# Projecting the next head group's queries and keys one step earlier in a fused attention and FFN kernel

### What is the reference?

```python
q, k, v = x @ Wq, x @ Wk, x @ Wv              # per head: 64, 64, 128 columns
s = clip(x @ Ws, -32, 32)                     # per head: 64 slots
z = cumlogsumexp(s, over tokens)
g = exp(z_before - z); p = exp(s - z)
hk = hk * g + k outer p;   ok = (q / 8) @ hk  # token by token
pv = softmax(ok)
hv = hv * g + p outer v;   o = pv @ hv
o = o * rsqrt(mean(o^2) + eps) * g_norm_weight * silu(x @ Wg)
x = layernorm(x + o @ Wo)
hidden = hadamard(silu(x @ W1.T) * (x @ W3.T))
x = layernorm(x + hidden @ W2.T)
```

### What does the change do?

For groups 1 to 3, the Q and K units are projected in the last step of the group before (steps 3, 7 and 11), between the gate and the output projection, and ScalarE copies them there. The first score products of the group join the stretch of score products at that step's end. The low part of the first KV pack of these groups is made by VectorE, after it has read the gate, with a semaphore of its own; GpSimd makes the other two. K waits for each pack by itself. VectorE takes 1/z chunk by chunk: chunk 0 at the junction, the others at the end of the step before theirs.

```diff
--- before.py
+++ after.py
@@ -117,13 +117,19 @@
     return "QK" if g else "KQ"
 
 
+KEYS_IN_STEP = [NC * g + NC - 1 for g in range(NG - 1)]
+LOW_BY_DVE = [("KV", g, 0) for g in range(1, NG)]
+
+
 def list_units():
     units = []
     for n in range(STEPS):
         g, c = divmod(n, NC)
         if c == 0:
-            units += [(kind, (g, a)) for kind in ("S", *projections(g), "HKV") for a in range(PAIRS)]
+            units += [(kind, (g, a)) for kind in ("S", *("" if g else projections(g)), "HKV") for a in range(PAIRS)]
         units += [("V", n)] + ([("G", n)] if n < LAST else [])
+        if n in KEYS_IN_STEP:
+            units += [(kind, (g + 1, a)) for kind in projections(g + 1) for a in range(PAIRS)]
         if n >= 2:
             units.append(("Y", n - 2))
     units += [("X1", 0), ("Y", STEPS - 2), ("X1", 1), ("Y", STEPS - 1), ("X1", 2), ("X1", 3)]
@@ -212,7 +218,7 @@
 
 def pack_count(*name):
 
-    return PACK_AT[name] + 1 - BY_DVE
+    return sum(pack not in LOW_BY_DVE for pack in PACKS[:PACK_AT[name] + 1]) - BY_DVE
 
 
 SLICE_VISITS = VISITS // W2_SLICES
@@ -343,7 +349,7 @@
         g_hi_ready, g_lo_ready = sem("g_hi_ready"), sem("g_lo_ready")
         unit_done, unit_read_act, unit_read_dve = sem("unit_done"), sem("unit_read_act"), sem("unit_read_dve")
         e_ready, scanned, inverted = sem("e_ready"), sem("scanned"), sem("inverted")
-        ke_done, ke_ready = sem("ke_done"), sem("ke_ready")
+        ke_done, ke_ready, keys_low_ready = sem("ke_done"), sem("ke_ready"), sem("keys_low_ready")
         qk_done, qk_ready = sem("qk_done"), sem("qk_ready")
         rz_done, rz_ready = sem("rz_done"), sem("rz_ready")
         ok_done, okz_ready, max_ready, sub_ready = (sem(n) for n in ("ok_done", "okz_ready", "max_ready", "sub_ready"))
@@ -448,6 +454,8 @@
 
                     if k - STAGES < BY_DVE:
                         sp.wait_ge(first_ready, FIRST_PARTS + k - STAGES + 1)
+                    elif PACKS[k - STAGES] in LOW_BY_DVE:
+                        sp.wait_ge(keys_low_ready, PACKS[k - STAGES][1])
                     else:
                         sp.wait_ge(pack_ready, pack_count(*PACKS[k - STAGES]))
                 buf, arrived, _ = stage_of(name)
@@ -484,6 +492,8 @@
             def split_low(*names):
 
                 for name in names:
+                    if name in LOW_BY_DVE:
+                        continue
                     hi, lo = parts(name)
                     pool.wait_ge(pack_hi_ready, PACK_AT[name] + 1)
                     at = span(name)
@@ -618,6 +628,11 @@
                 act.wait_ge(unit_done, unit_count(kind, which))
                 act.activation(dst, bank[UNIT_AT[kind, which] % 2][:, :], ACT.Copy).then_inc(unit_read_act, 1)
 
+            def copy_projections(g):
+                for kind in projections(g):
+                    for a in range(PAIRS):
+                        copy_unit(kind, (g, a), (qT if kind == "Q" else kT)[:, a, :])
+
             def copy_states(g, a):
 
 
@@ -669,10 +684,9 @@
                 split_high(*EARLY_IN_STEP.get(n, []))
                 if n >= 1:
                     square_o(n - 1)
+                if n == 0:
+                    copy_projections(g)
                 if c == 0:
-                    for kind in projections(g):
-                        for a in range(PAIRS):
-                            copy_unit(kind, (g, a), (qT if kind == "Q" else kT)[:, a, :])
                     for a in range(PAIRS):
                         copy_states(g, a)
                     split_high(*AT_JUNCTION.get(n, []))
@@ -701,6 +715,8 @@
                 split_high(*IN_STEP.get(n, [])[1:])
                 if 2 <= n < LAST:
                     tanh_gate(n)
+                if n in KEYS_IN_STEP:
+                    copy_projections(g + 1)
                 act.wait_ge(pvT_done, n + 1)
                 act.activation(pvT[:, :, :], bk_ok[:, 256:512].rearrange("p (a t) -> p a t", a=PAIRS), ACT.Copy)\
                     .then_inc(pvT_ready, 1)
@@ -841,9 +857,11 @@
                 dve.tensor_tensor_scan(zT[:, a, :], eT[:, a, :], eT[:, a, :], z_pre[:, PAIRS * g + a:PAIRS * g + a + 1],
                                        ALU.add, ALU.max).then_inc(scanned, 1)
 
-            def invert_z(g, a):
-                dve.wait_ge(scanned, PAIRS * g + a + 1)
-                dve.reciprocal(zT[:, a, :], zT[:, a, :]).then_inc(inverted, 1)
+            def invert_z(n):
+                g, c = divmod(n, NC)
+                t = slice(c * P, c * P + P)
+                dve.wait_ge(scanned, PAIRS * (g + 1))
+                dve.reciprocal(zT[:, :, t], zT[:, :, t]).then_inc(inverted, 1)
 
             def first_hk(g):
                 dve.wait_ge(hk_turned, g + 1)
@@ -987,8 +1005,7 @@
                 if n >= 2:
                     o_low(n - 2)
                 if c == 0:
-                    for a in range(PAIRS):
-                        invert_z(g, a)
+                    invert_z(n)
                 else:
                     mask_scores(n)
                     update_hv(n - 1)
@@ -1024,6 +1041,11 @@
                                          in1=row_sum[:, :], op0=ALU.mult, op1=ALU.mult).then_inc(eps_ready, 1)
                 if n < LAST:
                     silu_gate(n)
+                if n in KEYS_IN_STEP:
+                    name = LOW_BY_DVE[g]
+                    hi, lo = parts(name)
+                    dve.wait_ge(pack_hi_ready, PACK_AT[name] + 1)
+                    dve.tensor_tensor(lo, stage_of(name)[0][:, :], hi, ALU.subtract).then_inc(keys_low_ready, 1)
                 if 2 <= n < LAST:
                     add_y(n - 2)
                 if n >= SPLIT_FROM:
@@ -1035,6 +1057,8 @@
                     dve.tensor_tensor(ep[:, e], bk_ab[e][:, 1], mask, ALU.mult).then_inc(ep_ready, 1)
                 if n == LAST:
                     add_y(n - 2)
+                if c < NC - 1:
+                    invert_z(n + 1)
                 if c == 2 and g + 1 < NG:
                     sums_low(g + 1)
                 if n == LAST - 1:
@@ -1204,11 +1228,16 @@
                 if kind == "S":
                     pe.wait_ge(pack_ready, pack_count("XO", 1))
                 elif kind == "K":
-                    pe.wait_ge(pack_ready, max(pack_count("KV", g, i) for i in range(KV_PACKS)))
+                    if g:
+                        pe.wait_ge(keys_low_ready, g)
+                    else:
+                        pe.wait_ge(pack_ready, pack_count("KV", g, 0))
                 else:
                     pe.wait_ge(pack_ready, pack_count(kind, g))
 
                 def weights(k):
+                    if kind == "K" and k >= KT - KV_PACKS + 1:
+                        pe.wait_ge(pack_ready, pack_count("KV", g, k - (KT - KV_PACKS)))
                     if kind == "S":
                         half, at = divmod(g * GM + a * P, HALF)
                         return ws_hi[:, half, k, at:at + P], ws_lo[:, half, k, at:at + P]
@@ -1216,8 +1245,10 @@
                         return kv_hi[:, k, a, 0:P], kv_lo[:, k, a, 0:P]
                     return columns((kind, g), k * GM + a * P, P)
 
-                split_product(pe, out_bank[:, :], [(weights(k), (x_hi[:, k, :], x_lo[:, k, :])) for k in range(KT)])\
-                    .then_inc(unit_done, 1)
+                for k in range(KT):
+                    mm = split_product(pe, out_bank[:, :], [(weights(k), (x_hi[:, k, :], x_lo[:, k, :]))],
+                                       start=(k == 0), stop=(k == KT - 1))
+                mm.then_inc(unit_done, 1)
 
             def by_token(kind, n, blocks=range(KT)):
 
@@ -1392,12 +1423,13 @@
                     by_token("V", n, range(KT // 2))
                 if n >= 1:
                     values(n - 1)
-                if c == 0:
+                if n == 0:
                     for kind in projections(g):
                         for a in range(PAIRS):
                             transposed(kind, g, a)
-                        if n == 0 and kind == "K":
+                        if kind == "K":
                             turn_sums()
+                if c == 0:
                     for a in range(PAIRS):
                         first_states(g, a)
                     pe.wait_ge(unit_read_act, read_count(projections(g)[-1], (g, PAIRS - 1)))
@@ -1418,9 +1450,7 @@
                     mm = pe.transpose(bk_t[:, 256 + P * a:256 + P * a + P], eT[:, a, t], ident)
                 mm.then_inc(ke_done, 1)
 
-                if c == 0:
-                    if n:
-                        pe.wait_ge(ep_ready, 2 * n)
+                if n == 0:
                     score_products(t)
                 if c == 0:
                     turn_states(g)
@@ -1429,8 +1459,7 @@
 
                 if c:
                     pe.wait_ge(hv_ready, 2 * updates(g, c))
-                else:
-                    pe.wait_ge(inverted, PAIRS * (g + 1))
+                pe.wait_ge(inverted, n + 1)
                 for a in range(PAIRS):
```

(11 more changed lines are left out.)

### What did one profiled run look like?

How to read it: one execution, slowest core, us unless ns; L and a number is a source line. 1 busy time by engine, 2 the same in 40 slices (tenths; PEclk the granted TensorE clock), 3 DMA queues, 4 the chain that set the end, 5 groups by cost and what they waited for, 6 DMA issues and landing times.

```text
span 614.3 us, 8324 instructions; the slowest of 8 cores (612.8 to 614.5 us)
## 1 busy us (share of the span) xinstructions
PE 601.2 (98%) x3236; PEld 508.4 (83%) x3236; DVE 383.2 (62%) x661; ACT 253.8 (41%) x428; POOL 177.6 (29%) x135
## 2 busy tenths in 40 slices
PE   6999999999999999999999999999999999999996
PEld 4788888888888888888888888888887988888885
DVE  3898979797865656466773667736678542333334
ACT  4556643535423342535424355243634351333311
POOL 0000000000103350637415365334832661444301
PEclk8999999999999999999999999999999999999999
DMA  8736342330440330202122021301320432430001
GB/s 227 231 102 207 107 151 85 103 103 1 143 132 1 103 91 13 69 1 70 67 71 67 4 68 35 103 27 43 107 67 3 136 121 85 102 103 34 1 0 69
DMA packets 22134, 50.02 MB, mean 81 GB/s; under 512 B 1744, under 2 KB 10064, under 8 KB 21456
## 3 DMA queue, kind: packets, MB, share of 16 engines
q1 hardware_dynamic: 13264, 41.10, 21.9%
q10 hardware_dynamic: 8832, 8.39, 4.3%
HBM read 44.24 MB, written 5.24 MB: 81 GB/s over the span
## 4 chain that ended last, share of the span: by engine, by line
PE 94%; DVE 3%; DMA 1%; SPq 1%; issue 0%; ACT 0%; POOLq 0%; POOL 0%; DVEq 0%
PE bank L56 15%; PE bank L58 14%; PE bank L57 14%; PE bank L1278 5%; PE bk_ab L56 3%; PE bk_ab L58 3%; PE bk_ab L57 3%; PE bank L1283 2%; PE bk_ov L1330 2%; PE bk_ok L1452 2%; PE bk_ov L58 2%; PE bk_ov L57 2%; PE bk_ov L56 2%; PE bk_ab L1348 2%; PE bk_ok L56 2%; PE bk_ok L57 2%
## 5 line engine op out<-in xcount | busy, mean ns | idle before, releaser
L490 POOL TENSOR_TENSOR pack_lo<-stage,pack_hi 128x1024 fp32r<-128x1024 f32 x49 | 116.3, 2398 | 301.7 <-ACT pack_hi L546 280.7
L546 ACT ACTIVATE pack_hi<-stage 128x1024 fp32r<-128x1024 f32 x66 | 67.1, 1048 | 30.5 <-PE bk_ov L58 28.2
L56 PE MATMUL bank<-pack_hi,x_hi 128*128 128x512 f32 x124 | 52.9, 426 | 0.0
L58 PE MATMUL bank<-pack_hi,x_lo 128*128 128x512 f32 x124 | 48.9, 394 | 0.0
L57 PE MATMUL bank<-pack_lo,x_hi 128*128 128x512 f32 x124 | 48.6, 392 | 0.0
L56 PE MATMUL bank<-x_hi,pack_hi 128*128 128x512 f32 x116 | 45.5, 392 | 0.0
L58 PE MATMUL bank<-x_hi,pack_lo 128*128 128x512 f32 x116 | 45.2, 390 | 0.0
L57 PE MATMUL bank<-x_lo,pack_hi 128*128 128x512 f32 x116 | 45.2, 389 | 0.0
L766 DVE TENSOR_TENSOR proj<-proj 128x1024 f32<-128x1024 f32 x32 | 37.7, 1220 | 0.0
L56 PE MATMUL bank<-ws_hi,pack_hi 128*128 128x512 f32 x88 | 34.3, 390 | 0.0
L58 PE MATMUL bank<-ws_hi,pack_lo 128*128 128x512 f32 x88 | 34.3, 390 | 0.0
(11 more groups left out here) (329 smaller groups left out, 1625.9 us busy)
## 6 DMA issues: line engine op xcount, KB each, us to landing
stage<-w SPq DMA_DIRECT2D x16, 512.0 KB, 3.9
stage<-wkv SPq DMA_DIRECT2D x12, 512.0 KB, 3.7
stage<-x_pre SPq DMA_DIRECT2D x11, 512.0 KB, 4.4
proj<-w2t ACTq DMA_DIRECT2D x4, 1024.0 KB, 6.3
w2f<-rows ACTq DMA_DIRECT2D x4, 1024.0 KB, 5.6
stage<-wg SPq DMA_DIRECT2D x8, 512.0 KB, 3.2
stage<-wo SPq DMA_DIRECT2D x8, 512.0 KB, 4.0
stage<-w2f SPq DMA_DIRECT2D x8, 512.0 KB, 3.8
```

The source lines that it names most:

```text
L56: pe.matmul(out, a_hi, b_hi, start=(start and n == 0), stop=False)
L58: last = pe.matmul(out, a_lo, b_hi, start=False, stop=(stop and n == len(terms) - 1))
L490: pool.tensor_tensor(lo[:, at], stage_of(name)[0][:, at], hi[:, at], ALU.subtract).then_inc(pack_ready, 1)
L546: act.activation(parts(name)[0][:, span(name)], raw[:, span(name)], ACT.Copy).then_inc(pack_hi_ready, 1)
```

### How long did it take before?

| | |
|---|---|
| time, median of 3 | 617.4 us |
| the profiled execution | 616.61 us, span of its slowest core 614.5 us |
| spans of the 8 cores | 612.8 to 614.5 us |
| granted TensorE clock | 0.992 to 1.0 |
| TensorE busy | 601.2 us (98%) |
| TensorE weight loads | 508.4 us (83%) |
| VectorE / ScalarE / GpSimd busy | 383.2 (62%) / 253.8 (41%) / 177.6 us (29%) |
| chain that ended last | TensorE 94%, VectorE 3%, DMA 1% |
| longest wait of TensorE | 3.7 us, once, in the first 9 us |

### Did it help?

The kernel now needs 0.97% more time.

The changed kernel takes 623.4 us (median of 4) against 617.46 us for the kernel before (median of 4): a ratio of 1.0097, 95% interval 1.0083 to 1.0111, so 5.9 us slower. That is inside the stated range; the forecast of 621.3 us was 2.1 us too low.

What follows compares the result with a forecast made beforehand. The prediction took TensorE as the bound; waits of 2.4 + 0.5 + 0.6 + 1.3 = 4.8 us, less some 0.5, gave 617.4 + 4.3 = 621.7 us. It stated 621.3 us, 80% range 617.6 to 623.6.

Steps and rivals of the forecast that it cites:

- The first step of the forecast: Whole changed part: TensorE, busy for 98% of the span, is the bound; the change removes none of its work, only adds waits.
- The wait for the gate: Second Q unit waits until VectorE has read the gate from its bank: 1.2 us in steps 7 and 11, 0.5 in step 3.
- K's low pack: Before the K unit: VectorE's low pack, following the gate read, may cost another 0.2 us a group, 0.6 us in all.
- The wait for `o_low`: Transposes wait for o_low behind a chunk's 1/z: about 0.6 us twice, 0.1 in group 0, 1.3 us in all.
- The step that failed: First score products joined to another stretch: perhaps 0.1 us saved at each of three junctions, some 0.5 us in the sum.
- the term put at nothing: At the junctions: score products had covered the wait for the first state's copy; moving them was counted as costing nothing.
- The sum: Whole kernel: 4.8 us of waits less some 0.5 for joined stretches, 617.4 + 4.3 = 621.7 us; 621.3 us was predicted.
- The other side: Second Q unit: GpSimd starts packs later, VectorE reads the gate in time, only joined stretches count: 616.6 us; no separate chance.

### Why was the prediction right in the outcome, and where it was off?

**The main cause.** The change is 5.9 us slower (617.5 to 623.4 us) mainly because TensorE, in the last step of each of three head groups, now reaches the second Q unit before VectorE has read the gate out of the bank that this unit takes. VectorE is late since its tiny `row_eps` operation is held until GpSimd's running low pack ends: 2.34 us for 512 numbers. VectorE's low pack, which the first K unit needs, comes late behind it. With GpSimd's packs merely started after `row_eps`, it took 0.16 us, the waits for the gate and for K vanished, and the stretch from the end of step 0 to the end of step 15 fell from 287.05 to 282.89 us, 4.2 of the 5.8 us that it had grown. The time was then 618.28 us, 0.25% over the kernel before. The Trainium skill, page "SBUF — State Buffer", section "Who interferes with whom", says that a VectorE instruction with two SBUF inputs contends with a GpSimd instruction that reads SBUF, and that the order of issue decides which of the two blocks. The trace agrees: `row_eps` (2.34 us) and VectorE's low pack (2.89 us, against 1.2 us where it was not held), with both inputs in SBUF, were held; the read of the gate, with one input in PSUM, took 0.67 us beside GpSimd's running pack.

**The first step of the forecast was that TensorE is the bound and the change takes no work from it, so it can only add waits.** That held: TensorE is busy for 601.2 us before and 602.7 after, in the same 3236 products, and the waits are new.

**The wait for the gate was forecast at 1.2 us in steps 7 and 11 and 0.5 in step 3, with 0.2 a group for K's low pack: 3.5 us in all.** The mechanism was right and the size short: 4.2 us. From the first product of Q to the one that follows K it is 11.81, 12.51 and 12.48 us in steps 3, 7 and 11, against 10.89 us with the waits gone; that is the whole 4.2 us within rounding. The gap before the second Q unit loses 1.29 us in step 11 (1.52 us between products that are normally 0.23 apart). Most of the rest lies behind it: the second product after the gap starts 0.1 us late, K's start behind the held low pack loses 0.05 and its restart another 0.08. The forecast counted the idle time alone, not the restarts.

**The wait for `o_low`, the low part of the gated output, behind a chunk's 1/z was forecast at 0.6 us in steps 7 and 11 and 0.1 in step 3.** It was 0.59, 0.59 and 0.25 us: with the 1/z taken in an idle stretch of VectorE instead, steps 7, 11 and 3 became shorter by that much. In step 3 the size was guessed, not read from rows, and was too low. The idle time shown by the profile, 0.36 us, is smaller than the loss, as the ends of products are modelled; the distance between starts (0.96 us, against 0.45 with the wait gone) shows it better.

**The step that failed is the move itself, forecast as a gain of 0.5 us for joining the score products to another stretch, with nothing charged for the wait that they had covered.** The forecast had said that these products covered the wait for the copy of the first states, and that it counts nothing for the move; its sum then took 0.5 us off. The move was a loss of 0.2 us: with the waits for the gate, K and `o_low` taken away and the move kept, the stretch still took 281.46 us against 281.26 before. The credit was not too large: by the distances of starts, joined score products cost 0.34 us at a junction where they had taken 0.64 alone, 0.9 us saved at three junctions. What failed is the term put at nothing. TensorE now reaches the turn of the first states before ScalarE has copied them; the profile shows 1.1 us of idle time in three places, and by the starts it costs 0.43 us each, 1.3 us in all. The products of Q and K, 0.1 us shorter a junction at their new place, make up most of the difference to 0.2. No run took this wait alone away, so its price rests on these rows.

**The sum.** Its terms gave 621.7 us; the forecast said 621.3 us, and no reason was given for the 0.4 us between. The rest of the miss of 2.1 us is 0.7 us from the gate and K, 0.7 from the move and 0.1 from `o_low`; what is left is within the spread of the runs. The measured 623.4 us lies only 0.2 us inside the upper end of the stated range, 623.6 us.

**The other side, that VectorE reads the gate in time because GpSimd starts later, did not come.** GpSimd's pack began 0.07 us before `row_eps` in step 11, as before. In step 3 it did start later, 0.76 us before `row_eps` and no longer 1.32, and this made things worse: it also ended later, and `row_eps` was held for 1.67 us where it had been 1.12. What did not matter much was VectorE's added low pack: given back to GpSimd, steps 7 and 11 gained 0.15 and 0.18 us, and only step 3 gained 0.70, as GpSimd's first pack then began and ended earlier and the gate was read in time.

So the wait for the gate's bank, with K's wait for the low pack behind it, makes 4.2 us, the place of 1/z 1.4 to 1.5 us and the moved products 0.2 us, together 5.8 us. With VectorE reading the gate and making its low pack first, and 1/z taken where VectorE idles, the kernel took 617.4 us, 1.001 times the kernel before (1.0 to 1.0019): no gain, as the move took no work from TensorE and what its joined products saved went into the new wait.

### What carries over to other kernels?

Before a projection is moved to another place in a ring of two banks, find out which read frees the bank it will take, and when that read ends at the new place; work that fits by its length can still wait for its bank. Ask too which wait the moved work had covered at its old place, and charge for it. Look at the time of tiny operations: here 2.3 us for 128x4 elements was a hold by another engine, and the cure may be to start that other engine a little later, not to reorder the one that waits. An operation added at the end of an engine's step is added to the front of the next: put it where the engine idles.

### What was not expected of the hardware?

- When VectorE and GpSimd started within about 0.02 us of each other, either could win. With only the read of the gate moved ahead, the same step of the same kernel took 25.82 us on one core and 27.47 us on its neighbour, with VectorE's pack at 1.22 or 3.49 us. Of the 16 such cases (steps 7 and 11 on all eight cores of that run) VectorE's pack got in first in 12 and was held in 4. An order that leans on such a tie isn't stable. When VectorE's pack had been waiting for a while (2.26 us in all, in the run that made it ahead of the row sums), it got in between two packs of GpSimd that followed each other at once, and the second of those was held in its turn: the pair took 5.75 us instead of 4.72. This is step 7 of that run, on core 0:

```profile
304.32 2.26 DVE L1043 TENSOR_TENSOR pack_lo<-stage,pack_hi 128x1024 fp32r<-128x1024 f32 x1
...
303.09 5.75 POOL L500 TENSOR_TENSOR pack_lo<-stage,pack_hi 128x1024 fp32r<-128x1024 f32 x2
```

- A wait inside a run of equal products costs TensorE more than its idle time: the first product behind one is followed after 0.33 us instead of 0.23. It need not be the wait itself: the first 512-column product of a step, which comes behind other kinds of products with no wait, is followed after 0.34 us too.
- A reciprocal of half the elements took 1.74 us, against 3.32 us for the whole. Twice 1.74 less 3.32 is an estimate of its fixed part: 0.16 us.
